# Weighted sums of a causal attention in two halves of 64 keys on the upper and lower rows of TensorE's array

## The edit

In the first attention each step's weighted sum becomes two halves of 64 keys. In a half, one head's matmuls are done on rows 0 to 63 and the other head's on rows 64 to 127; in the second half the heads change sides, and it waits until the first half is done. The plan now counts 100 ns wherever TensorE goes between half-array and whole-array work, puts projections in bunches of three, lets them be done six steps before the group's end (before: ten), and cuts the 32 norm matmuls into four pieces. The settings of the second attention stay.

```diff
+    def units(self, n, r, half):
+        flip = (n + half) % 2
+        return [(h ^ flip, h, qt) for qt in range(r, 4) for h in ((1, 0) if flip else (0, 1))]
...
-                t += 110 + (4 - r) * 54
+                t += (14 + swap * full if rows else 110) + (4 - r) * 54
...
+                turn = rows and free and n > p - 4 and (batch or full or t + 640 <= end) and (
+                    gone + 3 * (batch == 0) <= 64 * (o + 1) // (self.hp - 6))
...
-                    cost = 2 * (4 - r) * 56
+                    t0 = max(t, last + 260) if rows and half else t
+                    cost = (4 - r) * 34 + 100 * full if rows else 2 * (4 - r) * 56
...
-                late = tiles and 64 - len(tiles) < 64 * (o + 1) // (self.hp - 10)
-                if tiles and (late or t + 265 <= end) and (tiles[0][2] or over(bank[0], t)):
+                if rows:
+                    cost = 218 + swap * (not full)
+                    late = batch < 3 and gone < 64 * (o + 1) // (self.hp - 6)
+                    go = late or turn or 0 < batch < 3 or t + cost <= end + 50
...
-    def norms(c):
-        t.wait_ge(S["sq"], 8 * (c + 1))
-        take(P.small)
-        for k in range(8):
+    def norms(c, piece):
+        t.wait_ge(S["sq"], 8 * c + 2 * (piece + 1))
+        if piece == 0:
+            take(P.small)
+        for k in (2 * piece, 2 * piece + 1):
...
-    def pv(n):
+    def pv(n, half):
...
+        if P.causal:
+            if half:
+                t.wait_ge(S["pv"], 2 * n + 1)
+            for part, h, qt in P.units(n, r, half):
+                bank, col = P.acc(h, qt)
+                v0 = kt * P.vst + (2 * c + h) * P.gw
+                rows = slice(part * 64, part * 64 + 64)
+                p0 = (n % PRING) * 1024 + h * 512 + qt * 128
+                mm = t.matmul(OB[bank][:, col:col + P.gw], PR[rows, p0:p0 + 128],
+                              VB[rows, v0:v0 + P.gw],
+                              start=(i == 0 and half == 0 and bank not in seen), stop=False,
+                              skip_group_check=True, tile_position=(part * 64, 0))
+                seen.add(bank)
+            mm.then_inc(S["pv"], 1)
+            return
```

More of the change, by code:

```diff
@@ L209, in __init__ @@
         self.small = 1 if self.causal else 0
+        self.parts = 2 if self.causal else 1
         self.pe = [[] for _ in range(self.steps + 40)]
@@ L329, in place @@
         n_pv = 0
+        piece = 0
+        full, last, rows = True, 0, self.causal
+        swap = 100 if rows else 0
         tiles = nrm = btr = bbc = None
@@ L332, in place @@
         for p in range(self.steps + 40):
-            if p >= self.steps and n_pv == self.steps and not otr:
+            if p >= self.steps and n_pv == 2 * self.steps and not otr:
                 break
@@ L339, in place @@
                     t = max(t, done[p - 2])
-                t += 110 + (4 - r) * 54
+                t += (14 + swap * full if rows else 110) + (4 - r) * 54
+                full = False
                 serve(t)
@@ L352, in place @@
                     tiles = [(c + 1, k, d) for k in range(8) for d in range(8)]
-            end = done[p] - 480 if p < self.steps else t + 1000
+            end = done[p] - (370 if rows else 480) if p < self.steps else t + 1000
+            batch = 0
             while True:
                 due = False
-                if n_pv < min(p - 1, self.steps):
-                    cc, gr, i, kt, r = self.step(n_pv)
-                    G = 4 * cc + gr
-                    before = ("sums", G - 1) if G and i == 0 else None
-                    mask = ("mask", n_pv) if self.causal and i < 4 else None
-                    ready = t >= done[n_pv] + 100 and over(before, t) and over(mask, t)
-                    cost = 2 * (4 - r) * 56
-                    must = n_pv <= p - 6
-                    if i == self.sizes[gr] - 1 and otr and otr[0] < G - 1:
-                        due = True
[L367 to L371, removed]
+                free = tiles and (tiles[0][2] or over(bank[0], t))
+                n, half = divmod(n_pv, 2)
+                gone = 64 - len(tiles) if tiles else 0
+                turn = rows and free and n > p - 4 and (batch or full or t + 640 <= end) and (
+                    gone + 3 * (batch == 0) <= 64 * (o + 1) // (self.hp - 6))
+                if n < min(p - 1, self.steps) and not (turn or rows and free and 0 < batch < 3):
+                    cc, gr, i, kt, r = self.step(n)
+                    G = 4 * cc + gr
+                    before = ("sums", G - 1) if G and i == 0 and half == 0 else None
+                    mask = ("mask", n) if self.causal and i < 4 and half == 0 else None
+                    t0 = max(t, last + 260) if rows and half else t
+                    ready = t >= done[n] + 100 and over(before, t) and over(mask, t)
+                    cost = (4 - r) * 34 + 100 * full if rows else 2 * (4 - r) * 56
+                    must = n <= p - 6
+                    if (half or not rows) and i == self.sizes[gr] - 1 and otr and otr[0] < G - 1:
+                        due = True
+                    elif must or (ready and t0 + cost <= end):
+                        t = until(mask, until(before, max(t0, done[n] + 100))) + cost
+                        full, last = False, t
+                        self.pe[p].append(("pv", n, half))
+                        n_pv += 1 if rows else 2
+                        if (half or not rows) and i == self.sizes[gr] - 1:
@@ L377, in place @@
                     t = until(bank[sm], until(("sums" if self.causal else "norm", otr[0]), t))
-                if otr and (due or t + 330 <= end) and over(bank[sm], t) and over(
+                if otr and not piece and (due or t + 330 <= end) and over(bank[sm], t) and over(
                         ("sums" if self.causal else "norm", otr[0]), t) and not (
@@ L381, in place @@
                     G = otr.pop(0)
-                    t += 330
+                    t += 230 + 100 * (not full) if rows else 330
+                    full = True
                     self.pe[p].append(("otr", G))
@@ L386, in place @@
                     continue
-                late = tiles and 64 - len(tiles) < 64 * (o + 1) // (self.hp - 10)
-                if tiles and (late or t + 265 <= end) and (tiles[0][2] or over(bank[0], t)):
+                if rows:
+                    cost = 218 + swap * (not full)
+                    late = batch < 3 and gone < 64 * (o + 1) // (self.hp - 6)
+                    go = late or turn or 0 < batch < 3 or t + cost <= end + 50
+                else:
+                    cost = 265
+                    go = gone < 64 * (o + 1) // (self.hp - 10) or t + cost <= end
+                if free and go:
                     cn, k, d = tiles.pop(0)
-                    t += 265
+                    t += cost
+                    full = True
+                    batch += 1
                     self.pe[p].append(("mm", cn, k, d))
@@ L400, in place @@
                     continue
-                if wsum and over(("wabs", NUNIT - 1), t) and over(bank[sm], t):
+                if wsum and not piece and over(("wabs", NUNIT - 1), t) and over(bank[sm], t):
                     t += 200
+                    full = True
                     self.pe[p].append(("wsum",))
@@ L408, in place @@
                 if nrm is not None and over(bank[sm], t) and over(("pjev", nrm, 7), t - 1300):
[L409 to L413, removed]
+                    cost = 500 + 100 * (not full) if rows else 500
+                    if rows and piece and t + cost > end and o < self.hp - 4 and not due:
+                        break
+                    t += cost
+                    full = True
+                    self.pe[p].append(("nrm", nrm, piece))
+                    piece += 1
+                    if piece == 4:
+                        bank[sm] = ("nmax", nrm)
+                        vector(t, "nmax", nrm)
+                        btr, nrm, piece = nrm, None, 0
                     continue
@@ L434, in place @@
                     continue
-                if p >= self.steps and n_pv == self.steps and otr:
+                if p >= self.steps and n_pv == 2 * self.steps and otr:
                     t += 200
@@ L576, in attn_sp @@
             k = PRE_LOAD.index(j)
-            s.wait_ge(S["pv"], P.steps)
+            s.wait_ge(S["pv"], P.parts * P.steps)
             s.wait_ge(S["stx%d" % k], 16)
@@ L643, in norms @@
                              g["CHALF"][:], start=True, stop=True)
-        i.then_inc(S["nrm"], 1)
+        if piece == 3:
+            i.then_inc(S["nrm"], 1)
     def bound_rows(c):
@@ L672, in scores @@
         mm.then_inc(S["score"], 1)
-    def pv(n):
+    def pv(n, half):
         c, gr, i, kt, r = P.step(n)
[L676 to L683, removed]
-        seen = set()
+        if half == 0:
+            if i == 0:
+                if 4 * c + gr:
+                    t.wait_ge(S["ofree"], 4 * c + gr)
+                else:
```

(18 more changed lines are left out.)

## The computation

```python
x = x + attn_a(layernorm(x), W_qkv, W_out)   # causal, 16 heads of 64  <- the change is here
x = x + ffn(layernorm(x), w1, conv_w, conv_b, w2)
x = x + attn_b(layernorm(x), ...)            # differential attention, not causal
x = x + ffn(layernorm(x), w1, conv_w, conv_b, w2)

def attn_a(x, W_qkv, W_out):
    q, k, v = split(x @ W_qkv)               # 16 heads of 64
    w = softmax(causal(q k^T / 8))           # over the keys
    return (w @ v) @ W_out
# ffn: both weight matrices are rounded to -1, 0, 1 times a scale, 1 / mean(abs(w))
```

## Where the time went without the edit

| | before |
|---|---|
| three runs, us | 2641.86, 2638.28, 2637.72 |
| median, us | 2638.28 |
| span of the profiled execution, slowest core, us | 2637.9 |
| spans of the 8 cores, us | 2620.6 to 2637.9 |
| TensorE busy over the span | 85% |
| ScalarE, VectorE busy over the span | 71%, 61% |
| granted TensorE clock, mean of a core | 0.936 to 0.942 |

### One profiled run, no edit

The page is one execution under the profiler, slowest core; times in us unless marked ns, Lnnn a source line. Parts: engine busy times, 40 slices in busy tenths (PEclk is TensorE's granted clock), DMA queues, the critical chain, the costliest instruction groups (busy, mean ns, idle before and its releaser), DMA issues.

```text
span 2637.9 us, 55015 instructions; the slowest of 8 cores (2620.6 to 2637.9 us)
## 1 busy us (share of the span) xinstructions
PE 2234.6 (85%) x17540; PEld 1276.1 (48%) x17540; DVE 1611.1 (61%) x3387; ACT 1870.8 (71%) x2471; POOL 625.0 (24%) x552
## 2 busy tenths in 40 slices
PE   4878888785688888997889999999986688888997
PEld 1434434343455555563445555555543455555563
DVE  2467787634877788772524545444444778877772
ACT  2567788742678777884459999999941677777885
POOL 2222222100033233334232222221100023333332
PEclk9989988897899999998899999999998889999999
DMA  7476676555001111003511000000327101111000
GB/s 211 160 216 201 200 223 210 183 175 210 33 9 49 49 49 41 33 33 111 161 49 34 18 18 18 18 2 2 97 85 258 41 9 49 49 49 41 33 33 32
DMA packets 103866, 230.26 MB, mean 87 GB/s; under 512 B 8226, under 2 KB 57508, under 8 KB 102564
## 3 DMA queue, kind: packets, MB, share of 16 engines
q1 hardware_dynamic: 103588, 226.75, 26.3%
HBM read 184.78 MB, written 41.94 MB: 86 GB/s over the span
## 4 chain that ended last, share of the span: by engine, by line
PE 50%; DVEq 14%; DVE 12%; ACT 9%; issue 8%; DMA 5%; POOL 2%; SPq 1%; ACTq 0%; POOLq 0%
PE f_y L1274 10%; PE f_h L1258 8%; PE s L668 7%; ACT PR L822 5%; PE o0b L690 4%; DVEq L1439 4%; PE m0b L628 4%; PE s L616 4%; PE s L757 3%; PE o1b L690 3%; DVEq L1429 3%; DVE T L1427 2%; PE m0a L628 2%; PE o2b L690 2%; ACT T L1324 2%
## 5 line engine op out<-in xcount | busy, mean ns | idle before, releaser
L822 ACT ACTIVATE PR<-s,LC 128x1024 bf16<-128x1024 f32 (+1 forms) x832 | 841.1, 1070 | 157.4 <-PE s L668 121.7
L1258 PE MATMUL f_h<-XQT,W1T 128*128 128x258 bf16 x4096 | 579.7, 290 | 148.3 <-DVE U L1430 135.1
L1258 PEld LDWEIGHTS f_h<-XQT,W1T 128*128 128x128 fp8e4 x4096 | 415.5, 103 | 329.9 <-issue 191.2
L1274 PE MATMUL f_y<-W2T,HQ 128*128 128x512 fp8e4 x2048 | 536.1, 391 | 22.8 <-ACT HQ L1357 15.5
L1390 POOL TENSOR_TENSOR HS<-HS,SB 128x1024 f32<-128x1024 f32 x128 | 325.3, 2570 | 320.4 <-ACT SB L1369 320.1
L1324 ACT ACTIVATE T<-f_h,CONVB,CONVP 128x256 f32<-128x256 f32 x512 | 285.6, 558 | 135.8 <-PE f_h L1258 131.1
L668 PE MATMUL s<-QT,KT 64*128 64x512 bf16 (+3 forms) x1664 | 325.9, 386 | 47.1 <-ACT PR L822 43.8
L1427 DVE SCALAR_TENSOR_TENSOR T<-f_h,CONVP,T 128x256 f32<-128x256 f32 x512 | 245.9, 480 | 190.1 <-ACT T L1324 164.4
L1274 PEld LDWEIGHTS f_y<-W2T,HQ 128*128 128x128 bf16 x2048 | 200.4, 100 | 211.4 <-issue 59.2
L1430 DVE SCALAR_TENSOR_TENSOR U<-f_h,CONVP,T 128x256 f32<-128x256 f32 x512 | 247.8, 484 | 40.8 <-issue 3.0
L1333 ACT ACTIVATE HS<-U 128x256 f32<-128x256 f32 x512 | 208.5, 408 | 46.0 <-DVE U L1430 45.9
(11 more groups left out here) (162 smaller groups left out, 2689.2 us busy)
## 6 DMA issues: line engine op xcount, KB each, us to landing
WU<-w SPq DMA_DIRECT2D x64, 512.0 KB, 5.2
AXIN<-w SPq DMA_DIRECT2D x44, 512.0 KB, 4.9
AXIN<-x SPq DMA_DIRECT2D x24, 512.0 KB, 6.4
WST<-wqkv SPq DMA_DIRECT2D x24, 512.0 KB, 7.8
AXIN<-xb SPq DMA_DIRECT2D x24, 512.0 KB, 4.9
W1T<-w1q SPq DMA_DIRECT2D x8, 1024.0 KB, 13.3
XIN<-xa SPq DMA_DIRECT2D x16, 512.0 KB, 5.7
W2T<-w2q SPq DMA_DIRECT2D x8, 1024.0 KB, 10.7
```

What stands on the lines that cost most here:

```text
L822: s.activation(free_ap(PR, (n % PRING) * 1024 + r * 128, w), free_ap(SC[n % 2], r * 128, w), AF.Exp, scale=0.125, bias=LC[:, 28 + c % 2:29 ...
L1258: mm = t.matmul(g["f_h%d" % (n % 3)][:, 0:XW], W1T[:, d * DH + ch * 128:d * DH + (ch + 1) * 128], XQT[:, x0 + d * XW:x0 + (d + 1) * XW], s ...
L1274: mm = t.matmul(g["f_y%d" % (2 * k + half)][:], HQ[:, (m % QRING) * TCH + k * 128:(m % QRING) * TCH + (k + 1) * 128], W2T[:, ch * D + half ...
```

## Forecast, written ahead of the run

It took ScalarE's exponentials, waiting mostly for late TensorE scores, to pace the first attention. Switches saved, 64 us, less 30 us for projections leave 34; less 9, 25 us off 2638 gives 2613 us, range 2588 to 2650.

## On the chip

Slower: a run takes 2.4% more time than it did.

| | before | after |
|---|---|---|
| median of the runs, us | 2638.0 | 2701.49 |
| ratio, with its 95% interval | | 1.0236 [1.0221, 1.0251] |
| span of the profiled execution, us | 2637.9 | 2700.5 |
| spans of the 8 cores, us | 2620.6 to 2637.9 | 2671.8 to 2700.5 |
| first attention's exponentials, first start to last end, us | 423.5 | 486.6 |

The kernel became 62.6 us longer in the profiled spans, and the first attention alone 63.1 us, so nothing outside it matters.

What follows compares the result with a forecast made beforehand.

Steps and rivals of the forecast that it cites:

- What bounds the stage: First causal attention: ScalarE's exponentials pace it, about 357 us of work in 423, the rest mostly waiting for scores and bound.
- The switch of the array's shape, 0.1 us: TensorE between scores and sums: two switches go in each of 320 steps, 64 us; projections' bunches cost 30 us.
- Upper and lower rows side by side: Weighted sums on TensorE: if both row halves run together, sixteen half matmuls take what eight whole ones took.
- The way to slower that the prediction named: Half-array matmuls don't overlap but start 32 ns apart: sums 71 us longer, ending near 2675 us; slower had chance 0.24.
- That leaves 34 us of TensorE time: First attention on TensorE: 64 us of switches saved less 30 us for projections' switches, sums costing the same.
- That the saved time reaches the end, but for 9 us: Whole kernel: of 34 us saved on TensorE, 9 are lost, so 25 us come off 2638.
- The bound, 7 us: Opening of each column group: projections may finish four steps later, so the bound's wait can grow some 1 us a group.
- A low clock as a reason for late scores: Last column group, without projections: the scores' remaining shortfall is also clock, granted at 0.66.

## Looking back

### Why the prediction was wrong

It forecast 2613 us and gave slower by over 0.2% a chance of 0.24; the kernel took 2701 us, outside the range of 2588 to 2650.

**The main cause** is the wait between the two halves of a weighted sum. The second half adds to the same sums from the other rows of the array, and the kernel lets it start only when the first half's results are in. In the changed kernel TensorE starts nothing for a median of 344 ns at 236 of 320 steps, where 26 would do: 75 us, of which some 40 reach the end. With that wait taken away, in the same order of work, the kernel took 1.0087 of the time before in place of 1.0236: some 40 us of the 63 lost. (Each PSUM bank then belongs to one side of the array and holds a mix of both heads, so that nothing needs the wait; such a kernel serves to measure and does not compute the attention.) In the order of work of the kernel before, the halves took 1.0269 with the wait and 0.9999 without it, likewise. The Trainium skill, TensorEngine Tiling (Array Packing), section Gotcha 1: PSUM Pressure, states that different row tiles cannot access one PSUM bank at the same time and that software must see to the order. The wait sees to it; these runs show its price, and none shows what would happen if the halves kept the exchange of banks and dropped the wait.

**What bounds the stage: right.** The prediction said that the exponentials pace it and that most of their idle time is waiting for late scores and for the bound. Those two waits hold 60.6 us of the 63.1 that the stage grew. Its estimate of 357 us of work for ScalarE was too high: the engine is busy 329.9 us of the 423.5, and 11.0 of the 13.9 us of waiting for the bound lie ahead of the stage. Neither enters the sum.

**The switch of the array's shape, 0.1 us: right in size, too many in number.** The way from scores to sums went from 0.32 to 0.23 us, and its median over the stage from 319 to 223 ns. The Trainium skill, TensorEngine Tiling (Array Packing), section Key Properties, says that changing the tiling mode drains TensorE; the 96 ns are in line with that. But the sum counted two switches in each of 320 steps before, 640, and two for each of 149 bunches after, 298. The order of work has 592 before, as some steps follow each other without one, and 348 after, as the transposes and norms switch too. At 0.1 us that is 24 us saved, not 34.

**Upper and lower rows side by side: right.** Sixteen half matmuls took 0.21 us from first to last start at a granted clock of 1.00, the higher of its two levels, where eight whole ones took some 0.22. The way to slower that the prediction named, halves that don't overlap, did not happen; that its 2675 us pointed the right way is luck.

**"That leaves 34 us of TensorE time": this step failed.** The sum counted switches and matmuls, and put the wait that stands in the diff, on a semaphore of the engine's own, at nothing without giving a reason. That term alone, 75 us, is twice the 34.

**That the saved time reaches the end, but for 9 us: failed too.** (Of the 9, 7 are for the bound; the other 2 have no source in the prediction.) In the old order of work, with halves and no wait, TensorE switched 378 times in place of 592, and the time stayed at 0.9999. The trace shows how. From scores to sums the median fell from 319 to 222 ns, but from sums to a projection it rose from 35 to 126, since the switch now stands there. Most of ScalarE's waiting for TensorE, 83 us in both kernels, is at scores with projections ahead of them: 48.7 us before, 49.2 with the halves. Elsewhere TensorE has slack, and its scores waited 34.8 us for ScalarE where they had waited 27.2. That this is why nothing came back is a reading of the traces; no run isolates it.

**The bound, 7 us: mis-sized.** The prediction let the wait for the bound, which opens a column group, grow by 7 us because the projections may end later. It grew by 27.2 us, from 13.9 to 41.1. But most of that is not a loss of its own: in the changed kernel with only the projections early again (and the norms in one piece) the bound's wait fell by 20.7 us, the wait on TensorE rose by 18.2 us, and the kernel took 1.0245.

**A low clock as a reason for late scores: open.** The prediction read 0.66 from 500 to 540 us, a stretch that begins in the group before; the last group as a whole had 0.76. After the change it had 0.54, and took 48.1 us in place of 46.7, so there the clock cost little. Over the whole stage the granted clock fell from 0.90 to 0.84, and with halves in the old order it was 0.83 with the wait and 0.90 without. Whether part of the wait's price comes by way of the clock, no run isolates.

**The rest, some 23 us, goes with the new order.** Whole sums placed in the changed order took 1.0094 of the time before, with an interval of 1.0058 to 1.0131, and halves without the wait 1.0087. Which part of the order costs it, the bunches of three, the deadlines or the new assumed costs, is open: without the wait, early projections moved the time from 1.0087 only to 1.0084, and the bunches were not tried alone.

### What to carry to other kernels

Before counting what a reshaped matmul saves, look for an order it brings between TensorE's own instructions: an engine that waits for its own semaphore starts nothing until the last result is in, here 0.34 us against 0.03. Count switches from the order of work as it is laid down, not as two for each step. Count a saving only in the steps where that engine is the late one; here, as the traces read, the switches saved in steps with slack were worth nothing, and in the others the switch only moved. When one wait shrinks and another grows by as much, as the bound's and the scores' did, the first was a symptom.

### What the runs showed of the hardware

Half-array matmuls of 65 columns on upper and lower rows, writing different PSUM banks, overlap: at a granted clock of 1.00 (the higher level) the two of a pair start a median of 4 to 15 ns apart, by kernel, and the pairs follow a median of 29 ns apart, where whole ones follow 32 ns apart. So sixteen halves took 0.21 us from first to last start and eight whole ones 0.22. A matmul's result lets a dependent one start 0.35 us after its own start, of which 0.19 us is the matmul's duration in the trace and 0.16 us the time from that end to the next start (304.62 to 304.97 us after). In the last group the granted clock fell to 0.54, from 0.76 before, while the group grew only from 46.7 to 48.1 us: here ScalarE's pace hid the slower TensorE clock.
